# VectorE's order in a place: the block turn of the pair two places back moves ahead of the readings of the new scores

## The chip, the core and the metric

The kernel runs on one core of a Trainium2 chip. Its metric is the device time of one execution in microseconds (us); lower is better. Three runs before the change took 1813.83, 1815.4 and 1820.91 us, a median of 1815.4.

## What is computed

Sixteen independent sequences (batches) of 256 tokens and 256 channels go through two layers. The first layer (L0) is an attention A with 16 heads of 64, from `x` to a context, then a residual and a layer norm. The second layer (L1) is a decoder block: attention B (16 heads of 16) on its own stream, attention C (16 heads of 16) on the context, and a feed-forward net with 1024 hidden channels, each followed by a residual and a layer norm. Everything is float32. Cut to what matters:

```
q, k, v = x @ Wq + bq, ctx @ Wk + bk, ctx @ Wv + bv            # A: 16 heads of 64
p = softmax(where(mask, -1e9, q k^T / 8));  x = LN(p v @ Wo + bo + x)
q, k, v = linear(x), linear(x), linear(x)                       # B: 16 heads of 16, masked
x = LN(x + linear(softmax(q k^T / 4) v))
q, k, v = linear(x), linear(ctx), linear(ctx)                   # C: 16 heads of 16, no mask
x = LN(x + linear(softmax(q k^T / 4) v))
x = LN(x + linear2(relu(linear1(x))))
```

## The kernel before

The work is cut into **pairs** of heads: eight for each of A, B and C, 24 for a batch, 384 in all. Two pairs make a quad. The batches are software-pipelined: one **body** of the program runs attention A of batch n beside B of batch n-1, C of batch n-2 and the feed-forward net of batch n-3. There are seventeen bodies; twelve of them are full (all streams present) and alike, each with 24 **places**, one for each pair: A0 to A5, B0, B1, C0, C1, B2, B3, A6, A7, C2, C3, B4 to B7, C4 to C7. A place is named after the pair whose scores are computed in it.

`Line` and `schedule` write out one list of steps for a body by hand, and every engine walks the same list and does its own part of each step, in that order, with semaphores between engines. The steps of one pair p at place g are:

- `S` at place g: TensorE computes the scores of both heads (`scores`, L773) into two of three rotating PSUM banks. VectorE reads them (`extremes`, L1071): four instructions, two for each head, that add the mask, write `prob` and leave the row extreme in `ext`. This is called **the readings** here. TensorE may compute the scores of the next pair only when the first head of this pair is read, since the banks rotate.
- `X` at place g: ScalarE takes the exponentials in place and their sums (`exps`, L901).
- `R` at place g+1: VectorE takes the reciprocals of the sums (`reciprocals`, L1081), after the readings of pair g+1, and GpSimd multiplies `prob` by them (`normalize`, L1182), two instructions, one for each head.
- `D` at place g+2, for the first pair of each quad in full bodies: VectorE turns `prob` in blocks of 32 by 32 (`turn_blocks`, L1093), two instructions into `blocks`. It waits for GpSimd's product of the same pair. SyncE then writes `blocks` to DRAM with four DMAs (`spill`, L595). This is called **the turn** here.
- `L` at place g+3: SyncE loads the data back into `prob_b`, with keys on the partitions (`load_back`, L602).
- `T0` and `T1` at place g+3, for the second pair of each quad: TensorE transposes `prob` (L797), and ScalarE copies it to `prob_t` (L911).
- `W` four places after the second pair: TensorE multiplies both turned pairs of the quad by the values (`weigh`, L820).

Between these stand the jobs of the place (projections, layer norms and so on, L654 on TensorE). The DMAs of a body are all issued by SyncE in the order of the list, and a wait of one holds back those behind it. Besides `blocks`, they save and spread the keys and queries of B and C (`save_queries`, L578, is one).

At every second place VectorE so far did, in this order: the four readings, the reciprocals of the pair before, the turn of the pair two back, then the jobs.

Of the kernel before, what the change touches and what calls it, by code (L numbers as in the profile page):

```python
# [18 lines left out]
BATCH, TOK, D = 16, 256, 256  # L19
# [20 lines left out]
LAG, BLOCKS = 3, 2  # L40
# [24 lines left out]
class Line:  # L65
# [4 lines left out]
    def __init__(self, steps, carried, blocked):  # L70
        self.steps = steps
        self.pairs = {g - len(carried): (p[1:], b) for g, (p, b) in enumerate(carried)}
        self.blocked = blocked
        self.places = 0

    def score(self, *pair):
        self.pairs[self.places] = pair, (pair[0], pair[1] // 2) in self.blocked
        self.steps.append(("S",) + pair)

    def advance(self, jobs):  # L80


        g, pairs, steps = self.places, self.pairs, self.steps

        def older(back, parity, by_blocks=None):
            pair, blocked = pairs.get(g - back, (None, None))
            return pair if pair and pair[1] % 2 == parity and by_blocks in (None, blocked) else None

        if g - 1 in pairs:
            steps.append(("R",) + pairs[g - 1][0])  # L90
        if older(BLOCKS, 0, True):
            steps.append(("D",) + older(BLOCKS, 0, True))
        if older(BLOCKS + 1, 0, True):
            steps.append(("L",) + older(BLOCKS + 1, 0, True))
        turn = older(LAG, 0, False) or older(LAG, 1)
        if turn:
            steps.append(("T0",) + turn)
        steps.extend(jobs)
        weigh = older(LAG + 1, 1)
        quad = weigh and (weigh[0], weigh[1] // 2, weigh[2])  # L100
        if quad:
            steps.append(("W",) + quad)
        if turn:
            steps.append(("T1",) + turn)
        if g in pairs:
            steps.append(("X",) + pairs[g][0])
        if quad:
            steps.append(("AV",) + quad)
        self.places += 1
# [1125 lines left out]
```

## Time and profile before

| what | value |
|---|---|
| median of three runs | 1815.4 us |
| the profiled execution's own time | 1820.59 us |
| its span in the trace | 1818.4 us |
| TensorE busy | 1714.5 us, 94% |
| VectorE busy | 1270.7 us, 70% |
| ScalarE busy | 1190.7 us, 65% |
| GpSimd busy | 985.4 us, 54% |
| mean granted clock of TensorE | 0.988 of full speed |

PE is TensorE's matmuls, PEld its weight loads, DVE VectorE, ACT ScalarE, POOL GpSimd, SPq SyncE's queue. Busy time is the time with an instruction in execution. The rest of the span of an engine is idle time, and the trace gives what ended each piece of it. Idle time matters only on the engine that sets the end, so the idle time of TensorE is the thing to look at.

### The profile page before, as it was taken

What the parts mean: (1) busy time and instruction counts of PE and PEld (TensorE: products, weight loads), DVE (VectorE), ACT (ScalarE), POOL (GpSimd) and SP (SyncE); (2) the same over time, 40 slices, a digit from 0 to 9 for tenths busy, and PEclk for the clock granted to TensorE, in tenths of its full rate; (3) what the DMA queues carried; (4) which work ended last, traced back from release to release, by engine and by line L of the source; (5) the groups of instructions that cost most, each with busy time, mean ns of one, the idle gap of its engine ahead of it and who ended that gap; (6) DMA issues with size and microseconds to landing.
All of it is one profiled execution on the core that took longest, in us unless ns stands there. A gap on an engine that the chain in (4) does not pass through costs nothing.

```text
span 1818.4 us, 36921 instructions
## 1 busy us (share of the span) xinstructions
PE 1714.5 (94%) x11328; PEld 1284.8 (71%) x11328; DVE 1270.7 (70%) x4778; ACT 1190.7 (65%) x3985; POOL 985.4 (54%) x1014
## 2 busy tenths in 40 slices
PE   8999999999999999999999999999999999998887
PEld 6777677777777777677777767777777777776556
DVE  4465766786768778676877858687786867667763
ACT  4374866667676666767666666776667677566752
POOL 2252745547465564747556464655647465455742
PEclk9999999999999999999999999999999999998899
DMA  7222226685766768576676847668575766613010
GB/s 252 89 97 100 82 79 216 181 279 158 238 192 203 251 172 277 163 249 185 204 250 175 280 134 240 207 192 264 179 253 158 242 214 175 198 65 134 30 58 12
DMA packets 215696, 324.11 MB, mean 178 GB/s; under 512 B 22992, under 2 KB 184144, under 8 KB 207056
## 3 DMA queue, kind: packets, MB, share of 16 engines
q1 hardware_dynamic: 215360, 321.73, 56.3%
q8 instruction: 95, 1.56, 0.4%
q14 instruction: 97, 0.79, 0.1%
q10 hardware_dynamic: 144, 0.03, 0.0%
HBM read 170.68 MB, written 150.99 MB: 177 GB/s over the span
## 4 chain that ended last, share of the span: by engine, by line
PE 77%; DMA 7%; DVE 6%; ACT 5%; SPq 3%; issue 2%; POOL 0%; POOLq 0%; DVEq 0%; ACTq 0%
PE ps_g L654 45%; PE ps_t L797 10%; PE ps_s L773 8%; PE ps_t L820 8%; DMA prob_b<-p_kept 4%; ACT prob L901 3%; DMA p_kept<-blocks 3%; PE ps_av L773 3%; PE ps_av L820 3%; DVE prob L1071 2%; SPq L595 1%; SPq L578 1%; PE ps_g L660 1%; DVE prob_b L1102 1%; DVE blocks L1093 1%
## 5 line engine op out<-in xcount | busy, mean ns | idle before, releaser
L1182 POOL TENSOR_TENSOR prob<-prob,recip 128x512 f32<-128x512 f32 x768 | 788.2, 1048 | 668.4 <-DVE recip L1081 668.1
L901 ACT ACTIVATE prob<-prob,ext 128x256 f32<-128x256 f32 x1536 | 757.2, 499 | 11.9 <-DVE ext L1071 11.5
L911 ACT ACTIVATE prob_t<-ps_t 128x512 f32<-128x512 f32 x384 | 226.4, 594 | 397.2 <-PE ps_t L797 396.5
L797 PE MATMUL ps_t<-ident,prob 128*128 128x128 f32 x1920 | 304.1, 283 | 7.2 <-DVE prob_b L1102 5.4
L901 ACT ACTIVATION_READ_ACCUMULATOR prob<-prob,ext 128x1 f32 x1536 | 295.6, 192 | 0.0
L797 PEld LDWEIGHTS ps_t<-ident,prob 128*128 128x128 f32 x1920 | 216.7, 142 | 93.3 <-issue 49.7
L1071 DVE CUSTOM_DVE_ANT_0 prob<-ps_s,mask_a 128x256 f32<-128x256 f32 x392 | 145.4, 421 | 84.0 <-PE ps_s L773 70.6
L1093 DVE STREAM_TRANSPOSE blocks<-prob 128x512 f32<-128x512 f32 x288 | 183.9, 676 | 3.1 <-POOL prob L1182 2.2
L1071 DVE CUSTOM_DVE_ANT_0 prob<-ps_s,zero 128x256 f32<-128x256 f32 x392 | 144.4, 418 | 47.0 <-PE ps_av L773 39.6
L1071 DVE CUSTOM_DVE_ANT_0 prob<-ps_s,mask_b 128x256 f32<-128x256 f32 x368 | 136.0, 417 | 24.3 <-PE ps_s L773 14.7
L773 PE MATMUL ps_s<-k_ctx,q 64*128 64x256 f32 x784 | 144.8, 402 | 5.5 <-DVE ext L1071 3.1
L654 PE MATMUL ps_g<-wo,k_ctx 128*128 128x256 f32 x512 | 121.0, 392 | 22.6 <-ACT k_ctx L920 21.6
L654 PE MATMUL ps_g<-x_t,wq 128*128 128x256 f32 x512 | 124.3, 386 | 5.8 <-DMA wq<-L_xattn_Wq 5.8
L1071 DVE DVE_READ_ACCUMULATOR2_ANT ext<- 128x1 f32 x1536 | 126.7, 82 | 0.0
L654 PEld LDWEIGHTS ps_g<-wo,k_ctx 128*128 128x128 f32 x512 | 97.2, 194 | 40.5 <-issue 26.1
L654 PE MATMUL ps_g<-c_t,wk 128*128 128x256 f32 x512 | 125.6, 388 | 0.0
L654 PE MATMUL ps_g<-x_t,wl 128*128 128x256 f32 x512 | 123.1, 384 | 1.2 <-ACT x_t L880 1.2
L654 PE MATMUL ps_g<-wv,c_t 128*128 128x256 f32 x512 | 121.0, 379 | 0.0
L654 PE MATMUL ps_g<-wl,h_t 128*128 128x256 f32 x512 | 116.8, 383 | 2.0 <-issue 2.0
L773 PEld LDWEIGHTS ps_s<-k_ctx,q 64*128 64x128 f32 x784 | 87.5, 186 | 32.6 <-issue 28.9
L654 PEld LDWEIGHTS ps_g<-x_t,wq 128*128 128x128 f32 x512 | 94.9, 192 | 19.4 <-issue 6.4
L654 PEld LDWEIGHTS ps_g<-wl,h_t 128*128 128x128 f32 x512 | 96.2, 192 | 14.9 <-issue 2.7
(104 smaller groups left out, 2967.7 us busy)
## 6 DMA issues: line engine op xcount, KB each, us to landing
p_kept<-blocks SPq DMA_DIRECT2D x576, 128.0 KB, 2.5
prob_b<-p_kept SPq DMA_DIRECT2D x144, 512.0 KB, 3.4
k_parts_C<-k_hl SPq DMA_DIRECT2D x64, 256.0 KB, 3.1
k_parts_B<-k_hl SPq DMA_DIRECT2D x64, 256.0 KB, 3.0
q_parts_B<-q_hl SPq DMA_DIRECT2D x64, 256.0 KB, 3.4
k_B<-k_parts_B SPq DMA_DIRECT2D x16, 1024.0 KB, 7.4
q_B<-q_parts_B SPq DMA_DIRECT2D x16, 1024.0 KB, 7.2
q_parts_C<-k_hl SPq DMA_DIRECT2D x64, 256.0 KB, 4.9
```

The source lines that it names most:

```text
L578: sp.dma_start(q_parts[s][:, part].rearrange("e r c t -> (r c) e t"), parts[:, part // 2]).then_inc(q_saved[s], 16)
L595: sp.dma_start(by_key[q], blocks[q * SLOT:(q + 1) * SLOT, :, :]).then_inc(spilled, 16)
L654: last = nc.tensor.matmul(out, lhs[i], rhs[i], start=i == 0, stop=i == n - 1)
L660: last = nc.tensor.transpose(ps[:, d, t * P:(t + 1) * P], src[:, t, d * P:(d + 1) * P], ident[:, :])
L773: last = nc.tensor.matmul(two(score_bank(body, step, e))[:, t, :], q[r, t * P:(t + 1) * P], k[r], start=True, stop=True)
L797: last = nc.tensor.transpose(two(ps_t[e])[:, kt, qt * P:(qt + 1) * P], src[:, e, qt, kt * P:(kt + 1) * P], ident[:, :])
L820: return nc.tensor.matmul(out, w, turned_pair, start=kt == 0, stop=kt == TT - 1, **tile)
L901: last = nc.scalar.activation(tile, tile, ACT.Exp, bias=ext[:, slot, e, t:t + 1], scale=-1.0, accum_out=sums[:, slot, e, t:t + 1])
L911: nc.scalar.activation(prob_t[:, e], two(ps_t[e]), ACT.Copy).then_inc(copied_second, 1)
L1071: last = nc.vector.tensor_tensor_reduce(out=prob[:, slot, e, t, :], in0=two(score_bank(body, step, e))[:, t, :], in1=mask, scale=-SCALE[s] ...
L1093: last = nc.vector.transpose(out[:, kt], src[:, kt])
L1182: nc.gpsimd.tensor_tensor(rows, rows, recip[:, slot, e].unsqueeze(2) .to_broadcast([P, TT, TOK]), ALU.mult).then_inc(normed[s], 1)
```

## The change

The step `D` is put at the start of its place, ahead of `S`, where it stood behind `S` and `R` before. So VectorE, at every second place of the full bodies (144 times in all), does the turn of the pair two places back first, then the four readings and the reciprocals. Nothing is added or removed, and no wait differs.

```diff
+    def begin(self):
+
+        if self.begun == self.places:
+            self.begun += 1
+            if self.older(BLOCKS, 0, True):
+                self.steps.append(("D",) + self.older(BLOCKS, 0, True))
 
     def score(self, *pair):
+        self.begin()
         self.pairs[self.places] = pair, (pair[0], pair[1] // 2) in self.blocked
         self.steps.append(("S",) + pair)
 
     def advance(self, jobs):
...
+        g, pairs, steps, older = self.places, self.pairs, self.steps, self.older
+        self.begin()
         if g - 1 in pairs:
             steps.append(("R",) + pairs[g - 1][0])
-        if older(BLOCKS, 0, True):
-            steps.append(("D",) + older(BLOCKS, 0, True))
         if older(BLOCKS + 1, 0, True):
             steps.append(("L",) + older(BLOCKS + 1, 0, True))
```

The helper `older`, a local function before, becomes a method that does the same.

The order of instructions on TensorE, ScalarE, GpSimd and SyncE is the same as before; only VectorE's differs. Here is VectorE at place C6 of a full body, before. `ISA prob,ext<-...` is a reading, with a short instruction behind it that stores its extreme.

```order
L983 TENSOR_TENSOR q<-ps_g,columns 128x512
L1071 ISA prob,ext<-ps_av,zero 128x256
L1071 ISA ext 128x1
L1071 ISA prob,ext<-ps_av,zero 128x256
L1071 ISA ext 128x1
L1071 ISA prob,ext<-ps_s,zero 128x256
L1071 ISA ext 128x1
L1071 ISA prob,ext<-ps_s,zero 128x256
L1071 ISA ext 128x1
L1081 RECIPROCAL recip<-sums 128x4
L1093 STREAM_TRANSPOSE blocks<-prob 128x4x4x32 x2
L983 TENSOR_TENSOR q<-ps_g,columns 128x512
```

And VectorE at the same place of the changed kernel, whose lines are six higher:

```order
L989 TENSOR_TENSOR q<-ps_g,columns 128x512
L1099 STREAM_TRANSPOSE blocks<-prob 128x4x4x32 x2
L1077 ISA prob,ext<-ps_av,zero 128x256
L1077 ISA ext 128x1
L1077 ISA prob,ext<-ps_av,zero 128x256
L1077 ISA ext 128x1
L1077 ISA prob,ext<-ps_s,zero 128x256
L1077 ISA ext 128x1
L1077 ISA prob,ext<-ps_s,zero 128x256
L1077 ISA ext 128x1
L1087 RECIPROCAL recip<-sums 128x4
L989 TENSOR_TENSOR q<-ps_g,columns 128x512
```

The turn of C4 has moved ahead of the four readings of C6's scores and the reciprocals of C5; the copy of a `q` projection ahead and the one behind stayed. At place A4 VectorE has this before, with a copy of values and an output of C ahead:

```order
L986 COPY v<-ps_g 128x2x256
L1114 SCALAR_TENSOR_TENSOR ctx_C<-ps_t,own,ctx_C 128x256
L1071 ISA prob,ext<-ps_av,mask_a 128x256
L1071 ISA ext 128x1
L1071 ISA prob,ext<-ps_av,mask_a 128x256
L1071 ISA ext 128x1
L1071 ISA prob,ext<-ps_s,mask_a 128x256
L1071 ISA ext 128x1
L1071 ISA prob,ext<-ps_s,mask_a 128x256
L1071 ISA ext 128x1
L1081 RECIPROCAL recip<-sums 128x4
L1093 STREAM_TRANSPOSE blocks<-prob 128x4x4x32 x2
```

and this in the changed kernel:

```order
L992 COPY v<-ps_g 128x2x256
L1120 SCALAR_TENSOR_TENSOR ctx_C<-ps_t,own,ctx_C 128x256
L1099 STREAM_TRANSPOSE blocks<-prob 128x4x4x32 x2
L1077 ISA prob,ext<-ps_av,mask_a 128x256
L1077 ISA ext 128x1
L1077 ISA prob,ext<-ps_av,mask_a 128x256
L1077 ISA ext 128x1
L1077 ISA prob,ext<-ps_s,mask_a 128x256
L1077 ISA ext 128x1
L1077 ISA prob,ext<-ps_s,mask_a 128x256
L1077 ISA ext 128x1
L1087 RECIPROCAL recip<-sums 128x4
```

Here the turn of A2 now follows the output of C directly.

## Rows read from the trace of the kernel before

**Rows 1.** The page: busy time, share of the span and instructions of each engine.

```profile
PE 1714.5 (94%) x11328; PEld 1284.8 (71%) x11328; DVE 1270.7 (70%) x4778; ACT 1190.7 (65%) x3985; POOL 985.4 (54%) x1014
```

**Rows 2.** One full body: busy time (instructions) of each engine, clock, DMA.

```profile
600.00:705.60 105.60, 101.38 (x680) 75.95 (x678) 78.65 (x298) 74.17 (x249) 60.87 (x63) 1.00 0.69 214
```

**Rows 3.** Waits, TensorE's and VectorE's: us in total, times, longest.

```profile
PE ps_g L654 <- ACT k_ctx L920: 21.6, 13, 1.7
PE ps_s L773 <- DVE ext L1071: 20.0, 23, 2.3
PE ps_t L820 <- DMA prob_b<-p_kept: 13.7, 12, 2.5
...
DVE blocks L1093 <- POOL prob L1182: 2.2, 12, 0.2
```

**Rows 4.** Groups by line: A's weighted product, busy, mean ns, idle before.

```profile
L820 PE MATMUL ps_t<-prob_b,v 128*64 128x256 f32 x384 | 52.9, 396 | 17.0 <-DMA prob_b<-p_kept 12.6 <-issue 3.9 <-ACT prob_t L911 0.4
```

**Rows 5.** Timeline of VectorE at place C6: start, us, instruction, idle before.

```profile
683.71 0.42 DVE L1071 CUSTOM_DVE_ANT_0 prob<-ps_av,zero 128x256 f32<-128x256 f32 x1 [0.27 <-PE ps_s L773]
...
684.06 0.42 DVE L1071 CUSTOM_DVE_ANT_0 prob<-ps_av,zero 128x256 f32<-128x256 f32 x1
...
685.18 1.27 DVE L1093 STREAM_TRANSPOSE blocks<-prob 128x512 f32<-128x512 f32 x2
...
686.96 0.90 DVE L1047 TENSOR_SCALAR res_ln<-res_ln,mv_ln,rstd_ln 128x256 f32<-128x256 f32 x2
```

**Rows 6.** Timeline of GpSimd at place C5: the product of C4.

```profile
682.94 2.04 POOL L1182 TENSOR_TENSOR prob<-prob,recip 128x512 f32<-128x512 f32 x2 [1.53 <-DVE recip L1081]
```

**Rows 7.** Timeline of VectorE: a turn with readings right behind it.

```profile
636.38 1.27 DVE L1093 STREAM_TRANSPOSE blocks<-prob 128x512 f32<-128x512 f32 x2
637.57 0.39 DVE L1071 CUSTOM_DVE_ANT_0 prob<-ps_s,mask_b 128x256 f32<-128x256 f32 x1
```

**Rows 8.** Timeline: A7's second reading, and TensorE's scores of C2.

```profile
648.08 0.42 DVE L1071 CUSTOM_DVE_ANT_0 prob<-ps_av,mask_a 128x256 f32<-128x256 f32 x1
...
648.65 0.35 PE L773 MATMUL ps_s<-k_C,q_C 64*128 64x256 f32 x1
```

**Rows 9.** Timeline of TensorE at place C7: its scores.

```profile
686.25 0.38 PE L773 MATMUL ps_s<-k_C,q_C 64*128 64x256 f32 x1
```

**Rows 10.** Timeline: the turn at place C2, and TensorE's scores of C3.

```profile
651.49 0.71 DVE L1093 STREAM_TRANSPOSE blocks<-prob 128x512 f32<-128x512 f32 x1 [0.18 <-POOL prob L1182]
...
653.57 0.51 PE L773 MATMUL ps_s<-k_C,q_C 64*128 64x256 f32 x4
```

**Rows 11.** Timeline of ScalarE and TensorE at places B5 and B6.

```profile
662.48 0.51 ACT L901 ACTIVATE prob<-prob,ext 128x256 f32<-128x256 f32 x1
...
667.38 0.89 PE L654 MATMUL ps_g<-wo,k_ctx 128*128 128x256 f32 x3 [1.72 <-ACT k_ctx L920]
```

**Rows 12.** Timeline of VectorE and GpSimd: a layer norm beside a product.

```profile
614.64 1.43 DVE L1047 TENSOR_SCALAR res_ln<-res_ln,mv_ln,rstd_ln 128x256 f32<-128x256 f32 x2
...
614.80 2.17 POOL L1182 TENSOR_TENSOR prob<-prob,recip 128x512 f32<-128x512 f32 x2 [1.72 <-DVE recip L1081]
```

**Rows 13.** Timeline of VectorE and GpSimd at places A3 and A4.

```profile
606.44 0.48 DVE L1114 SCALAR_TENSOR_TENSOR ctx_C<-ps_t,own,ctx_C 128x256 f32<-128x256 f32 x1 [0.34 <-PE ps_t L820]
607.58 0.42 DVE L1071 CUSTOM_DVE_ANT_0 prob<-ps_av,mask_a 128x256 f32<-128x256 f32 x1 [0.65 <-PE ps_s L773]
...
609.05 1.28 DVE L1093 STREAM_TRANSPOSE blocks<-prob 128x512 f32<-128x512 f32 x2
...
603.54 2.04 POOL L1182 TENSOR_TENSOR prob<-prob,recip 128x512 f32<-128x512 f32 x2 [3.99 <-DVE recip L1081]
```

**Rows 14.** Timeline of SyncE's queue from place A4, and TensorE at place B1.

```profile
607.35 2.55 SPq L578 DMA_DIRECT2D q_parts_C<-k_hl  x4
610.35 3.09 SPq L595 DMA_DIRECT2D p_kept<-blocks  x4
...
623.10 0.44 PE L820 MATMUL ps_t<-prob_b,v 128*64 128x256 f32 x2 [1.74 <-DMA prob_b<-p_kept]
```

More of the change, by code:

```diff
@@ L73, in __init__, with older @@
         self.blocked = blocked
-        self.places = 0
+        self.places = self.begun = 0
+    def older(self, back, parity=None, by_blocks=None):
+        pair, blocked = self.pairs.get(self.places - back, (None, None))
+        return pair if pair and parity in (None, pair[1] % 2) and by_blocks in (None, blocked) else None
+    def begin(self):
[3 more added lines that the diff above has]
+                self.steps.append(("D",) + self.older(BLOCKS, 0, True))
     def score(self, *pair):
+        self.begin()
         self.pairs[self.places] = pair, (pair[0], pair[1] // 2) in self.blocked
@@ L80, in advance @@
     def advance(self, jobs):
[L83 to L87, printed above, removed]
+        g, pairs, steps, older = self.places, self.pairs, self.steps, self.older
+        self.begin()
         if g - 1 in pairs:
             steps.append(("R",) + pairs[g - 1][0])
-        if older(BLOCKS, 0, True):
-            steps.append(("D",) + older(BLOCKS, 0, True))
         if older(BLOCKS + 1, 0, True):
```

## The prediction

> **What bounds the kernel now.** The page first: TensorE is busy 1714.5 us of a span of 1818.4, the others 54 to 70% [rows 1]. So a change on VectorE counts only where TensorE comes to wait more, or less. A full body is the unit to look at: it takes 105.6 us, TensorE is busy in 101.38 of them at full granted clock, and so has 4.2 us of idle time [rows 2]. Twelve bodies are full and alike, and only they contain turns in blocks; the idle time at the start and the end of the kernel is out of reach. The view of waits then shows what TensorE waited for: the copy of A's output by ScalarE, 21.6 us in 13 times, the readings by VectorE, 20.0 us, and turned pairs on their way from DRAM, 13.7 us [rows 3]. Of that last wait 12.6 us are ahead of the products of A [rows 4]. In the example body it is the wait at place B1, 1.74 us [rows 14], and the one for ScalarE is 1.72 us at place B6 [rows 11]. The first is what an earlier turn could shorten. The timelines of single places give the rest.
>
> **What the change moves, and what it costs.** Nothing is added; 144 turns of 1.27 us change places with four readings and a reciprocal. Two opposite effects follow, and both are read place by place. (a) The turn, and so its four DMAs, can start earlier. (b) The readings start later, by the turn, and by whatever VectorE now waits for GpSimd's product of the pair to be turned. Today the readings cover that wait: it is 2.2 us in 12 times [rows 3]. Behind the readings queue the reciprocals, GpSimd's next product, ScalarE's exponentials and, above all, TensorE's next scores, which need a bank that the first head's readings free.
>
> *Place C6, a loss.* GpSimd ends the product of C4 at 682.94 + 2.04 = 684.98 [rows 6]. VectorE starts its readings at 683.71 and the turn at 685.18 [rows 5], so today it waits for nothing there. Turned round, it is idle until 684.98 and the turn starts at about 685.02. A reading right behind a turn starts 637.57 - 636.38 = 1.19 after the turn's start [rows 7], so at 686.21 rather than at 683.71. The second reading ends 684.06 + 0.42 - 683.71 = 0.77 after the start of the first [rows 5], at 686.98. TensorE's scores follow such an end by 648.65 - 648.50 = 0.15, as at the change from A7 to C2, where they wait for it today [rows 8]. So the scores of C7 start at 687.13, where they stand at 686.25 now [rows 9]: 0.88 later. TensorE is strictly in order and has no idle time ahead of these scores, so it stands still. The product of C4 can't come earlier: its reciprocals are released by ScalarE's exponentials, not by VectorE's order. All twelve bodies repeat this spacing to within 0.15 us (one stands in the rows), so the term is 12 x 0.88 = 10.6 us. That it is given back later needs an idle time of TensorE whose cause doesn't move with it, and both that I found (B1 and B6) hang on chains that start at TensorE's own work.
>
> *Place C2, a small loss.* The turn of A6 waits for GpSimd already [rows 10], and keeps its start at 651.49. The readings go from ahead of it to 651.49 + 1.19 = 652.68; the second ends at 653.45 and the scores of C3 can start at 653.60, against 653.57 now [rows 10]: 0.03, or 0.4 us for 12 bodies. That closeness is the danger of this place: the readings there are over 3 us later.
>
> *The other places.* At C0, B2 and A6 VectorE waits for scores long enough for the turn to fit in ahead. At A0, A2, B4, B6 and C4 the readings come 0.6 to 1.7 us later, by the same working an estimate, inside the distance to the next scores except for some 0.1 at C4, which the wait at C6 swallows. B0 delays TensorE's scores of B1 by about 0.2 us, just ahead of the wait for DRAM at B1, which covers it. They are counted at nothing.
>
> *Place A4, the gain.* The turn of A2 feeds the product at B1. VectorE is free at 606.92 and GpSimd's product ended at 605.58, while the turn starts at 609.05 after readings that began at 607.58 [rows 13]. So the turn can start 2.1 us earlier and end at about 608.2. But SyncE is still issuing four DMAs of C's queries, from 607.35 for 2.55 us, to 609.90, and the turn's DMAs start at 610.35 today [rows 14]. They can come forward by 0.45 us at most, not 2.1. The wait at B1 is 12.6 / 12 = 1.05 us in the mean [rows 4], and bodies differ in it from nothing to 2.5 us [rows 3]. The bounds are 0 (the data of the queries is ahead of them on the DMA engines anyway) and the whole 12.6 us. The nearest row is SyncE's own 0.45; with eight bodies that wait longer than this and little in the others it makes 4.2 us, which I take.
>
> *Sum.* 10.6 + 0.4 - 4.2 = 6.8 us slower, with bounds of 11.0 - 12.6 = -1.6 and +11.0. The profiled execution took 1820.6 and would take 1827.4. It lies 5.2 above the median of the runs, so the forecast on their scale is 1815.4 + 6.8 = 1822.2 us.
>
> **A rule weighed.** Ahead of the change the layer norm at C6 (two instructions) takes 0.90 us, overlapping the end of a product of GpSimd by less than half [rows 5]; the same pair of instructions, started with a product beside it, takes 1.43, and that product 2.17 rather than 2.04 [rows 12]. At C6 the reciprocals now come directly ahead of a `q` copy and this norm, so GpSimd's product runs beside it and the pair would take the longer time, 0.53 more. The Trainium skill, "SBUF — State Buffer", section "Who interferes with whom", says that a single-input copy or scalar operation of VectorE in its two-port mode and a GpSimd instruction exclude each other for their whole length; the trace agrees with its 1.43. By the page alone each instruction could wait for a whole product; by the row it is 0.53. With either left off the path the sum stays. The delay would fall on C7's readings, where about 1.1 us are left before TensorE needs them for A0; it is a rival below.
>
> **The rivals.**
> 1. *The turn's DMAs gain nothing* at A4, as the DMA engines are the limit there. For it: SyncE's issues take 3.09 us for the four [rows 14], long for such small transfers. The losses then stand alone: +11.0, 1826.4 us.
> 2. *The delay from C2 reaches ScalarE.* From C2 on VectorE has little idle time, and each of C2, B4 pushes work back; B4's exponentials start at 662.48, and the copy that ends TensorE's 1.72 us at B6 hangs on them [rows 11]. By my working the reading that they need keeps some 0.9 us. It decides when the readings of B4 come more than this beyond my estimate; for 1 us more it costs 12 us: 1822 + 12 = 1834 us.
> 3. *The port*: the norm's 0.53 us come onto the path in each body: +6.4, so 1828.6 us. Against it speaks the 1.1 us of distance.
> 4. *Faster.* The turn's earlier DMAs empty SyncE's queue and the DMA engines ahead of A4, so that the wait at B1 vanishes (-12.6), and C6's product of GpSimd comes early enough for no wait. It decides if the product of C4 ends by 684.1, 0.9 earlier. 1815.4 - 12.6 = 1802.8 us. Against it: ScalarE times that product.
> 5. *Nothing reaches TensorE*, because the scores of C7 have a cover that I don't see and SyncE gains nothing: 1815.4 us.
>
> **How the numbers follow.** Chances: the forecast 0.47 (its own range 1815 to 1825), rival 1 0.13, rival 2 0.13, rival 3 0.05, rival 4 0.14, rival 5 0.08. The predicted time is the forecast's, 1822. The range of 1809 to 1833 leaves out rival 4 and half of rival 2, 0.2. A measurement of this kernel can tell about 0.5%, or 9 us, from no change. Forecast and rival 5 lie within it: 0.55. Slower are rivals 1 to 3, 0.31; faster is rival 4, 0.14.
>
> **What the profile of the changed kernel would show.** TensorE's waits for the readings grow from 20.0 by about 10 us in 12 more times, all ahead of the scores of C7. The turn's waits for GpSimd grow from 2.2 us to some 100, as most turns would now wait, many of them where VectorE waited for scores before. The wait for DRAM ahead of A's products falls from 12.6 to 8 or 9. The wait of 1.72 at B6 stays in length. A full body takes about 0.6 us more than now. I am wrong if the scores of C7 start without a wait, if the wait at B6 grows, or if the wait at B1 goes altogether.

## The result, and the profile after

The changed kernel takes 1831.16 us, the median of four runs (1829.46 to 1832.26), and the kernel before took 1815.5 beside it on the same chip. The ratio is 1.008, with a 95% interval of 1.0058 to 1.0103: slower by 15.7 us, or 0.8%. That is more than twice the sum of 6.8 us, and beyond the 0.5% that the likeliest case stayed within. It is inside the predicted range, near its upper end of 1833, and that is partly luck: the range reached so far up to leave room for half of rival 2, which did not happen. The profiled execution took 1829.46 us, 1.7 below its median, while that of before lay 5.1 above its own. So the two spans, 1827.2 and 1818.4, differ by 8.8 us only, and the places below tell more than the spans do.

The page, busy time of each engine, to be read against [rows 1]:

```profile
PE 1712.1 (94%) x11328; PEld 1281.0 (70%) x11328; DVE 1289.6 (71%) x4778; ACT 1197.6 (66%) x3985; POOL 985.6 (54%) x1014
```

TensorE does the same work. VectorE is busy 18.9 us longer with the same 4778 instructions; the prediction had only 0.53 us a body of it, or 6.4 us, in its rival 3, and the last section comes back to it. The view of waits, TensorE's and VectorE's (us in total, times, longest), against [rows 3]:

```profile
PE ps_s L779 <- DVE ext L1077: 29.4, 39, 2.3
...
PE ps_g L660 <- ACT k_ctx L926: 16.2, 13, 1.3
...
PE ps_t L826 <- DMA prob_b<-p_kept: 13.2, 11, 2.0
PE ps_t L826 <- DVE v L992: 9.6, 12, 0.9
...
DVE blocks L1099 <- POOL prob L1188: 105.2, 75, 2.2
...
DVE blocks L1099 <- DMA p_kept<-blocks: 27.8, 15, 4.2
```

Four things are to be seen. TensorE's waits for the readings grew by 9.4 us, in 16 more times. The wait for turned pairs from DRAM did not fall. A wait of 0.8 us in every body is new (`v`, at place B5), and the one for ScalarE at B6 fell by 5.4. VectorE's turns now wait for GpSimd 105.2 us, and 27.8 more for an earlier turn's four DMAs to have read the tile `blocks`. The group of A's weighted product by lines (busy, mean ns, idle before), against [rows 4]:

```profile
L826 PE MATMUL ps_t<-prob_b,v 128*64 128x256 f32 x384 | 52.0, 391 | 22.8 <-DMA prob_b<-p_kept 13.2 <-DVE v L992 9.6
```

The place C6 in the same body as [rows 5], VectorE first (start, us, instruction, idle before):

```profile
682.89 0.18 DVE L1087 RECIPROCAL recip<-sums 128x4 f32<-128x4 f32 x1 [0.75 <-ACT prob L907]
682.99 0.66 DVE L989 TENSOR_TENSOR q<-ps_g,columns 128x512 f32<-128x512 f32 x1
685.22 1.31 DVE L1099 STREAM_TRANSPOSE blocks<-prob 128x512 f32<-128x512 f32 x2 [1.58 <-POOL prob L1188]
686.45 0.39 DVE L1077 CUSTOM_DVE_ANT_0 prob<-ps_av,zero 128x256 f32<-128x256 f32 x1
...
686.77 0.42 DVE L1077 CUSTOM_DVE_ANT_0 prob<-ps_av,zero 128x256 f32<-128x256 f32 x1
...
688.47 1.82 DVE L1053 TENSOR_SCALAR res_ln<-res_ln,mv_ln,rstd_ln 128x256 f32<-128x256 f32 x2
```

GpSimd in the same stretch, against [rows 6]:

```profile
683.15 2.04 POOL L1188 TENSOR_TENSOR prob<-prob,recip 128x512 f32<-128x512 f32 x2 [0.34 <-DVE recip L1087]
688.06 2.09 POOL L1188 TENSOR_TENSOR prob<-prob,recip 128x512 f32<-128x512 f32 x2 [2.87 <-DVE recip L1087]
```

And TensorE, against [rows 9]: the scores of C6, and those of C7.

```profile
683.42 0.38 PE L779 MATMUL ps_s<-k_C,q_C 64*128 64x256 f32 x1
...
687.35 0.35 PE L779 MATMUL ps_s<-k_C,q_C 64*128 64x256 f32 x1 [0.67 <-DVE ext L1077]
```

The product ends at 683.15 + 2.04 = 685.19, and the turn starts 0.03 later, after 1.58 us of idle time. The second reading ends at 687.19, and TensorE's scores of C7 follow 0.16 behind it, after standing still for 0.67. This is the predicted chain, link by link.

Since bodies drift against each other, the best measure of a place is the time from TensorE's scores there to its scores at the next place. At C6 it is 687.35 - 683.41 = 3.94 here (the bank `ps_av`'s scores start at 683.41). The table gives medians over the twelve full bodies (for B1 the mean), worked out from the timelines in this way; places that aren't in it moved by less than 0.03.

| place | before | after | difference |
|---|---|---|---|
| A2 | 5.98 | 6.15 | +0.17 |
| B0 | 4.15 | 4.33 | +0.18 |
| B1 (mean) | 5.50 | 5.38 | -0.12 |
| C2 | 4.91 | 4.95 | +0.04 |
| B5 | 2.73 | 3.17 | +0.44 |
| B6 | 6.87 | 6.43 | -0.44 |
| C4 | 3.18 | 3.33 | +0.15 |
| C6 | 3.19 | 3.93 | +0.74 |

B5 and B6 cancel in these medians. C6, C4, A2, B0 and C2 together are 1.28 us a body, or 12 x 1.28 = 15.4 us, beside the measured 15.7. That the two are so close is in part luck, as medians leave out what only some bodies have: the body as a whole grew by 0.87 us in the mean, 10.4 us for twelve, because B1 is shorter and because the profile of before has spells at a lower clock that the changed kernel's has not (last section). B1's mean is the one that also moves between executions of the same kernel: 5.50 here, 5.27 in another profile of before.

### The profile page after: what moved, and what is told of

It is laid out like the page before. It is cut to its first block, busy times and chain, and to the rows that moved or that the text cites. A ratio compares the mean times of both kernels' runs of the same rounds, so it can differ in the third digit from the quotient of the medians.

```text
span 1827.2 us, 36921 instructions
## 1 busy us (share of the span) xinstructions
PE 1712.1 (94%) x11328; PEld 1281.0 (70%) x11328; DVE 1289.6 (71%) x4778; ACT 1197.6 (66%) x3985; POOL 985.6 (54%) x1014
## 3 DMA queue, kind: packets, MB, share of 16 engines
q8 instruction: 95, 1.56, 0.3%
## 4 chain that ended last, share of the span: by engine, by line
PE 64%; DVE 9%; DMA 8%; ACT 7%; SPq 5%; issue 4%; POOL 3%; DVEq 0%; POOLq 0%
PE ps_g L660 38%; PE ps_t L803 8%; PE ps_s L779 6%; PE ps_t L826 6%; ACT prob L907 4%; DMA p_kept<-blocks 4%; DVE prob L1077 4%; DMA prob_b<-p_kept 3%; PE ps_av L826 3%; POOL prob L1188 3%; SPq L584 2%; PE ps_av L779 2%; SPq L601 2%; DVE res_ln L1053 1%; ACT prob_t L917 1%
## 5 line engine op out<-in xcount | busy, mean ns | idle before, releaser
L1099 DVE STREAM_TRANSPOSE blocks<-prob 128x512 f32<-128x512 f32 x288 | 187.4, 688 | 134.8 <-POOL prob L1188 105.2
L660 PEld LDWEIGHTS ps_g<-c_t,wk 128*128 128x128 f32 x512 | 92.8, 190 | 17.9 <-issue 4.0
```

Of the source, the lines that this page charges most:

```text
L660: last = nc.tensor.matmul(out, lhs[i], rhs[i], start=i == 0, stop=i == n - 1)
L1099: last = nc.vector.transpose(out[:, kt], src[:, kt])
```

## The experiments

In all of them a list says at which places the turn goes first; at the others it stays behind the readings and the reciprocals. They ran in three groups, each on one chip with 27 to 35 runs of the kernel before beside it; these spread from 1804 to 1830 us. One profile of a kernel can therefore lie several us from its median, and verdicts rest on the ratios. A ratio and its 95% interval come from all executions beside one another, not from the two medians, and can differ from the medians' quotient by 0.2%.

### C6 alone, all but C6, A4 alone, and nothing

These take the prediction's sum apart.

**Turn first at C6 only.**

```
 def score(self, *pair):
+    if pair[:2] in {("C", 6)}:
+        self.begin()
 ...
+        self.begin()     # in advance, behind the R step
```

> Only place C6 of the twelve full bodies has the turn ahead of the readings; all other places are as before. Theory (the loss is TensorE standing still for the first head's readings at C6, which now queue behind a turn that waits for GpSimd): the scores of C7 start 0.88 us later than before in each body, so about 10 us in all, 1825 to 1826 us. Rival (the loss comes from the DMAs that the earlier turns issue, and C6 is covered): within 2 us of before, 1814 to 1818 us.

Measured: 1823.9 us beside 1812.92, a ratio of 1.0061 (1.0043 to 1.008), so 11.0 us. TensorE's waits:

```profile
PE ps_s L781 <- DVE ext L1079: 31.5, 36, 2.3
...
PE ps_t L828 <- DMA prob_b<-p_kept: 10.6, 9, 1.6
```

The wait for the readings is 11.5 us above [rows 3]. C6's interval is 4.07, while C4 and A2 stand as before (3.19 and 5.98). One place of twelve makes more than two thirds of the loss.

**Turn first everywhere but at C6.**

```
+TURN_FIRST = every turn place except ("C", 6)
```

> All places but C6 have the turn first. Theory: of the 15.7 us that the change costs about 10 are gone, so 1819 to 1822 us, the rest being small waits at A2, B0, C2 and C4 (0.04 to 0.18 us in a body each). Rival (DMAs of the earlier turns collide): 1828 us or more, nearly as slow as the whole change.

Measured: 1811.95 us beside 1812.92, ratio 0.999 (0.9972 to 1.0008). The loss is gone, and with it more than the 10 us expected (1819 to 1822); waits of TensorE:

```profile
PE ps_s L781 <- DVE ext L1079: 20.4, 24, 2.3
...
PE ps_t L828 <- DMA prob_b<-p_kept: 6.0, 5, 2.2
```

The readings cost what they cost before, and the wait for DRAM is 6.0, half of it. C4, B0 and C2 still take 3.33, 4.33 and 4.95: their loss, 0.37 us a body or 4.4 us, belongs to their own turns. Two things pay for it: the DRAM wait that is saved, and a clock that does not fall in any of its twelve bodies, as in the change itself (last section). A2 takes 5.98, as with C6 alone; its 0.17 needs both kinds of turn.

**Turn first at A4 only.**

```
+TURN_FIRST = {("A", 4)}
```

> Only place A4 has the turn first, the one place where I saw a gain. Theory (SyncE is still issuing the four query DMAs of C, so that the turn's own DMAs can start only 0.45 us earlier): 0 to 4 us faster than before, 1811 to 1815 us. Rival (the 2.1 us by which the turn starts earlier reach the product of B1): 8 to 12 us faster, 1803 to 1807 us.

Measured: 1815.14 us, ratio 1.0001 (0.9981 to 1.0021); the predicted gain of 4.2 us, 0.23%, lies outside of this interval, if not by much (0.9977 against 0.9981). Its wait row, which is to be read with the next kernel's:

```profile
PE ps_t L828 <- DMA prob_b<-p_kept: 8.2, 8, 3.5
```

**The kernel before once more, without an edit.**

> The kernel before, unchanged, as a second profile: how much of the wait of 12.6 us for data from DRAM ahead of A's products belongs to the one execution that was profiled (1820.6 us, 5 above the median). Theory: the time is 1815 us and this wait is nearer 7 than 13 us. Rival: the wait is the same and the 5 us lie elsewhere.

Measured: 1817.21 us, ratio 1.0003 (0.9976 to 1.003). So the same kernel gave 10.8 us where [rows 3] have 13.7, and the 8.2 above is no proof of a gain:

```profile
PE ps_t L820 <- DMA prob_b<-p_kept: 10.8, 9, 2.8
```

### The turn between the heads

If the loss at C6 is that the first head's bank comes free late, reading that head ahead of the turn must remove it.

```
 def score(self, *pair):
-    self.begin()
     self.steps.append(("S",) + pair)      # the first head's two readings
+    self.begin()                          # the turn
+    self.steps.append(("S2",) + pair)     # the second head's
```

> At every turn place the turn stands between the readings of the first and of the second head, so that the bank which TensorE waits for is freed before the turn's wait for GpSimd, and the turn still starts earlier than before the change. Theory (the loss is the bank, held by the first head's readings behind the turn): the scores of C7 start 3.19 us after those of C6, as before, B0, C2 and C4 lose nothing either, and the time is 8 to 16 us below the whole change's, 0.990 to 0.997 of before. Rival (the later reciprocals, products and exponentials are what costs at C6): these are as late as in the whole change, so it stays at 1.005 or more.

Measured: 1821.12 us beside 1815.91, ratio 1.0022 (0.9996 to 1.0048), which lies between the two expectations. VectorE at C6 of the example body:

```profile
685.66 0.42 DVE L1079 CUSTOM_DVE_ANT_0 prob<-ps_av,zero 128x256 f32<-128x256 f32 x1
...
686.62 1.30 DVE L1101 STREAM_TRANSPOSE blocks<-prob 128x512 f32<-128x512 f32 x2 [0.53 <-POOL prob L1190]
687.85 0.39 DVE L1079 CUSTOM_DVE_ANT_0 prob<-ps_s,zero 128x256 f32<-128x256 f32 x1
```

TensorE's scores of C7 start at 687.85 here, which is 3.18 after those of C6 (684.67) and without a wait, as before the change. The intervals at C4, A2 and B0 are those of before too, and the wait for the readings is 19.1 us. So the bank of the first head is what TensorE waited for at C6. The expected gain on the kernel before (0.990 to 0.997) did not come, though: the wait for DRAM is 12.5 us, as long as it was.

### SyncE's query saves moved behind the turn's DMAs

The earlier turn of A4 did not bring its DMAs forward. Medians over the bodies, in us after TensorE's scores of A4:

| | before | after |
|---|---|---|
| turn starts | 2.75 | 0.72 |
| SyncE's last query save issued | 4.04 | 4.13 |
| the turn's first DMA issued | 4.14 | 4.20 |
| its four DMAs landed | 10.26 | 10.28 |
| the load back landed | 16.19 | 16.46 |

The turn is 2.0 us earlier and its DMAs not at all. (When they land also moves between executions: at 9.52 in the second profile of before, at 10.24 in the repeat of the change.) SyncE's queue from A4 in the body of [rows 14], and TensorE at B1:

```profile
608.32 2.58 SPq L584 DMA_DIRECT2D q_parts_C<-k_hl  x4
611.01 3.64 SPq L601 DMA_DIRECT2D p_kept<-blocks  x4
```
```profile
623.31 1.08 PE L826 MATMUL ps_t<-prob_b,v 128*64 128x256 f32 x8 [0.79 <-DMA prob_b<-p_kept]
```

The saves end at 610.90 and the turn's DMAs follow at 611.01. The turn had ended at 609.18. Before, the two stood 0.45 apart in this body, and by the median only 0.1: I had taken the gap of one body for that of twelve. The next kernels put the saves behind:

```
-        ("A", 3): [job("k", 2), dma("save q", "C"), job("v", 1)],
-        ("A", 4): [dma("q", "C"), job("oc"), job("vs")],
-        ("A", 5): [ln("ln2")],
+        ("A", 3): [job("k", 2), job("v", 1)],
+        ("A", 4): [dma("save q", "C"), job("oc"), job("vs")],
+        ("A", 5): [dma("q", "C"), ln("ln2")],
```

**The whole change, with the saves later.**

> The whole change, and SyncE issues the four DMAs that save C's queries behind the turn's DMAs of place A4, not ahead of them, and the spread of these queries one place later, behind the load back. Theory (SyncE's order kept the earlier turn at A4 from gaining): the turn's data is back before the product at B1 needs it, the wait of 13.2 us ahead of A's products falls below 4 us, and the time is 8 to 12 us below the whole change's. Rival (the DMA engines are the limit at A4, whatever SyncE's order): the wait stays above 9 us and the time within 3 us of the whole change's.

Measured: 1827.42 us beside 1815.91, ratio 1.006 (1.0037 to 1.0082). SyncE's queue:

```profile
612.43 2.14 SPq L601 DMA_DIRECT2D p_kept<-blocks  x4
614.61 2.83 SPq L584 DMA_DIRECT2D q_parts_C<-k_hl  x4
```

The turn's DMAs are issued 1.92 after A4's scores, landed at 6.96 rather than 10.28, and there is no wait for DRAM ahead of A's products any more. So the saves did hold them; whether by SyncE's order or by their own transfers, the kernel before with this edit tells below. Of the 13.2 us less came back than expected: the ratio went from 1.008 to 1.006. TensorE now waits 2.9 us in all ahead of C0's scores, which need the queries, and 2.3 us ahead of C1's for the readings (C0 takes 3.45 where it took 3.18), and C6, C4, A2 and B0 cost what they did (3.93, 3.33, 6.14, 4.33).

**The turn between the heads, with the saves later.**

> Both of the other two edits: the turn between the two heads' readings, and C's query saves behind the turn's DMAs. Theory: both losses and the wait for DRAM go, a full body takes 105.2 to 105.5 us, and the time is 0.985 to 0.992 of before. Rival: the wait for DRAM remains and it is no better than the split alone.

Measured: 1815.26 us, ratio 0.9984 (0.9962 to 1.0007): no wait for DRAM ahead of A's products, none of the losses at the places, and a time that can't be told from before. What stands in the place of the DRAM wait is this row:

```profile
PE ps_s L780 <- issue: 9.3, 10, 1.5
```

Of it 8.5 us are ahead of C0's scores. The view names no releaser, but these scores start 0.09 us after C's queries have landed in eleven of the twelve bodies, where the kernel before has 3.1 us or more between the two. The turn between the heads starts 1.97 us after A4's scores, and so the saves behind it are issued only from 5.13, where the change with this edit has 4.20.

**Before, with the saves later.**

> The kernel before, with C's query saves behind the turn's DMAs of A4, and the turn still last. Theory (the saves, not the turn's place, are what holds the data at A4 back): the turn ends 4.0 us after the scores of A4 start, as SyncE ends the saves today, so the turn's DMAs start at the same time as before but have the DMA engines to themselves; the wait at B1 falls from about 11 us in all to under 4, and C0 waits longer for the queries, as these start 3 us later; net within 5 us of before. Rival: the wait at B1 stays.

Measured: 1817.1 us beside 1812.86, ratio 1.0045 (1.0018 to 1.0071). The wait for DRAM is gone here as well, though the turn is where it was: its first DMA is issued at 4.05 after A4's scores, as before (4.14), but the four have landed at 7.92 rather than at 10.26 (9.52 in the second profile of before). So the saves' own transfers held the turn's data by 1.6 to 2.3 us, whatever the time at which SyncE came to it. An earlier turn is not needed to take the wait at B1 away.

The kernel is slower all the same. Its turn starts at 2.75, so that the queries' saves are issued from 5.87, where they are from 4.20 with the turn first, and the wait moves on to the queries:

```profile
PE ps_s L773 <- issue: 11.8, 10, 2.4
```

Of this 10.9 us are ahead of C0's scores, in ten of twelve bodies: as much as the wait at B1 was. That explains why nothing is gained, not why 4 us are lost. Its profiled body is not longer than that of before (106.45 against 106.81 in the mean); three of its twelve executions, of 1829.8 to 1830.6 us, have a mean granted clock of 0.985 where the others have 0.986 to 0.992. What slowed them stays open.

### The places that cost something left out

**Turn first at the eight places other than B0, C2, C4 and C6.**

```
+TURN_FIRST = {A0, A2, A4, C0, B2, A6, B4, B6}
```

> The turn goes first at the eight places A0, A2, A4, C0, B2, A6, B4 and B6, and stays last at B0, C2, C4 and C6, the four whose scores to the next place grew when the turn moved. Theory: TensorE loses nothing at any place, so against all but C6 it gains the 0.18 + 0.04 + 0.15 us of a body, 4 us in all, and is 0.993 to 0.998 of before. Rival (the earlier turns at B0 to C4 helped something): no faster than all but C6, 0.999 or more.

Measured: 1811.95 us beside 1815.91, ratio 0.9972 (0.9944 to 1.0). That is as expected, if the interval only just reaches 1. All places stand as before, and the wait for DRAM is lower than in any kernel with the saves in their place except for the one without C6:

```profile
PE ps_t L828 <- DMA prob_b<-p_kept: 6.6, 9, 1.3
```

**The same eight, and between the heads at the other four.**

```
+BETWEEN = {B0, C2, C4, C6}
```

> The turn goes first at the eight places that lose nothing by it, and stands between the readings of the two heads at B0, C2, C4 and C6. Theory: no place takes longer than before, as with the eight alone, and the turns at the other four gain nothing that TensorE waits for, so it is within 3 us of the eight alone, 0.995 to 0.999 of before. Rival (every earlier turn empties SyncE's queue for A4): clearly faster than the eight alone, the wait ahead of A's products under 4 us.

Measured: 1828.12 us beside 1812.86, ratio 1.0083 (1.0057 to 1.011). This missed its expectation badly. It is as slow as the change itself, with C6 at 3.19, as before. Waits of TensorE, and the worst one's place:

```profile
PE ps_s L784 <- DVE ext L1083: 21.4, 25, 2.3
...
PE ps_t L831 <- DMA prob_b<-p_kept: 18.0, 12, 2.2
```
```profile
627.54 1.79 PE L831 MATMUL ps_t<-prob_b,v 128*64 128x256 f32 x8 [1.98 <-DMA prob_b<-p_kept]
```

A second effect of the late places is seen here: the wait for DRAM is 18.0 us, 17.8 of it at B1, and A2 takes 6.30. What differs from the eight-place kernel is nothing but the turn between the heads at four places, so these four cause it, though TensorE doesn't wait there. The traces suggest a path. VectorE comes to A0 late, and there it makes the parts of B's keys and queries (`k_hl`) that SyncE has to save ahead of the next DMAs. The lag is the start of the first such part after TensorE's scores of A0, the median over the bodies; the waits are those at B1 over eleven bodies:

| kernel | lag at A0 | waits at B1 |
|---|---|---|
| before; again | 5.68; 5.68 | 11.4; 10.3 |
| A4 only | 5.68 | 7.8 |
| all but C6 | 5.85 | 6.1 |
| eight places | 5.85 | 5.0 |
| C6 only | 6.28 | 10.6 |
| between the heads, all places | 6.66 | 11.6 |
| the change; again | 7.19; 7.18 | 13.0; 10.5 |
| eight, and four between | 7.35 | 17.8 |

Kernels with many early turns in A and little lag (5.85) wait 5 to 6 us, and those with both wait 10.5 to 17.8. So early turns seem to lower this wait, and the lag to take it back; two profiles of one kernel differ by 1.1 and 2.5 us in it. That the lag itself is the cause is not shown; no kernel here changes it alone. With four between, the turn's first DMA at A4 is issued 4.61 after the scores and the load back lands at 16.72, against 4.13 and 15.59 with the eight alone; but the change, with nearly the same lag, has 4.20 and 16.46.

**The eight places, with the saves later.** Both edits together:

> The eight places with the turn first, and C's query saves behind the turn's DMAs of A4. Theory: the wait at B1 goes, as in the whole change with that edit, but the queries come back later and C0's scores wait for them (0.3 to 0.8 us in a body), so a full body takes 105.3 to 105.9 us and the time is 0.991 to 0.997 of before. Rival: C0's wait takes all of the gain, and it is no faster than the eight alone.

Measured: 1808.45 us beside 1812.86, ratio 0.9974 (0.9956 to 0.9992), the only interval of these kernels wholly below 1, and by little. TensorE's waits for the readings are 22.9 us and none is left for DRAM ahead of A's products; the second row holds 2.0 us of waiting for the queries ahead of C0's scores:

```profile
PE ps_s L781 <- DVE ext L1079: 22.9, 32, 2.3
PE ps_s L781 <- issue: 2.7, 3, 1.5
```

Against the eight alone (0.9972) no gain can be seen, so the rival of this expectation, no faster than the eight alone, is what the ratios show. Against the kernel before with the saves later (1.0045, on the same chip in the same group) it is 8.7 us faster, and the wait ahead of C0's scores is shorter by 8.9 (2.0 against 10.9). So with the saves later the worth of the earlier turn at A4 is, by these rows, not in its own DMAs but in the query saves that can follow it sooner; no run has A4 alone with that edit.

**The change once more.**

> The whole change once more, beside the others of this job: how stable its ratio of 1.008 is. Theory: a body has the waits at C6, A2, B0, C2 and C4 again (0.74, 0.17, 0.18, 0.04, 0.15 us) and the ratio is between 1.006 and 1.010.

Measured: 1831.7 us beside 1812.86, ratio 1.0104 (1.0085 to 1.0123). The places repeat (C6 3.93, C4 3.33, A2 6.14, B0 4.33), and its wait for DRAM is 11.7.

## Why the prediction was right about the loss at C6 and wrong about the gain at A4

**C6, +0.88 a body: right.** The interval grew by 0.74 there, the wait seen by TensorE is 0.67, and with C6 alone the kernel loses 11.0 us where the term was 10.6. In the full change C4 takes 0.15 of it ahead. Splitting the heads, which leaves the first head's bank as it was, removes it.

**C2, +0.03: right,** at 0.04. Rival 2, a delay from C2 that makes the wait at B6 longer, did not come: that wait became shorter. A delay from C2 did reach TensorE, but at B5 (below).

**A4, -4.2: this step failed.** It took SyncE's gap of 0.45 us from one body and gave it to eight. The median gap was 0.1, and the turn's DMAs landed at 10.28 instead of 10.26. My rival 1 had the right result, nothing gained, and a good part of the reason: it named the DMA engines as the limit. With the saves behind, the turn's DMAs land 3.3 us earlier in the changed kernel, and 1.6 to 2.3 us earlier in the kernel before, where they are issued no sooner than they were. So half or more of the delay was the saves' transfers, and only the rest SyncE's order. The wait for DRAM ahead of A's products is 13.2 us, or 11.7 in the repeat, against 12.6 and 10.5 before. With this gain gone the sum is rival 1's +11.0, and most of the rest of the 15.7 is the next point.

**The other places, counted at nothing: failed too, at B0 and A2.** B0 +0.18 and A2 +0.17 are 4.2 us over twelve bodies. B0's 0.2 and C4's 0.1 were in the working; I let B1's wait cover the one and C6's the other. C4's is inside the 0.88 indeed (0.74 + 0.15 = 0.89). B0's is not covered: the wait for DRAM at B1 did not shrink by it. That this is because a later VectorE makes later saves, so that the cover moved along, is my reading and not shown. A2's 0.17 wasn't seen at all. TensorE waits there for a layer norm's result, which is ready 1.54 us after A2's scores start in the example body, where it was at 0.04; the product that needs it starts 0.15 later, at 1.69 rather than 1.56. It appears only in kernels whose lag at A0 is above 7 us (6.15 and 6.14 for the change and its repeat, 6.14 for the change with the saves later, 6.30 for the kernel with four between), not with a lag of 6.66 or less (5.98). The sum from the measured terms is 0.74 + 0.15 + 0.18 + 0.17 + 0.04 = 1.28 a body, where the prediction had 0.88 + 0.03 - 0.35 = 0.56.

**The port, rival 3, was understated.** The norm at C6 took 1.82 us rather than the 1.43 of [rows 12], and it did not stop there: the mask's conversion behind it and the turn at A0 came late too.

```profile
692.05 1.11 DVE L980 TENSOR_SCALAR mask_a<-mask_u 128x512 bf16<-128x512 uint8 x1
694.09 1.31 DVE L1099 STREAM_TRANSPOSE blocks<-prob 128x512 f32<-128x512 f32 x2 [0.93 <-POOL prob L1188]
```

Before, that conversion read:

```profile
690.15 0.57 DVE L974 TENSOR_SCALAR mask_a<-mask_u 128x512 bf16<-128x512 uint8 x1
```

It had taken half as long. C7's readings had the distance that I had given them, and C7's interval stayed (3.95 and 3.94), so the price of 6.4 us at C7 was rightly refused. What I missed is that VectorE carried the delay on, through A0, to A2. The port is one part of that delay: with C6 alone, which has both longer times, the lag at A0 is 6.28 against 5.68, and in the change it is 7.19.

**B5 and B6.** I said that the wait of 1.72 at B6 [rows 11] would stay. It became 1.28, as a new one of 0.79 stands ahead of it at B5, where TensorE needs the copy of `v` that VectorE makes behind B4's turn. The turn first at B4 is not enough for that: the kernels with the eight places have it and keep B5 at 2.73. Only those with C2's turn ahead of both heads as well have the new wait, so it is read as VectorE's delay from C2 on; no kernel has C2's turn first by itself:

```profile
663.33 1.08 PE L826 MATMUL ps_t<-prob_b,v 128*64 128x256 f32 x8 [0.79 <-DVE v L992]
...
667.58 1.75 PE L660 MATMUL ps_g<-wo,k_ctx 128*128 128x256 f32 x7 [1.28 <-ACT k_ctx L926]
```

In intervals that is +0.44 and -0.44: time that is lost ahead of a wait for something with its own clock is given back in it. This is the cover that I had refused to C6 rightly, and never looked for at B5. By the medians it costs nothing; the last section shows that it does something for the clock.

**The signs in the profile.** The waits for readings grew by 9.4 us (10 forecast), and the turn's waits for GpSimd to 105.2 (about 100 forecast). The body grew by 0.87 in the mean, 106.81 to 107.68, where 0.6 was forecast; the sum of the changed places' medians is 1.28, as the profile of before held longer waits and three spells at the lower clock (below). The DRAM wait was to fall to 8 or 9 and did not. The chance of 0.31 for slower was too low: the gain at A4 and the two places counted at nothing (B0 and A2) all erred the same way.

## What to carry to other kernels

Before moving an instruction ahead of others in an in-order queue, compare the end of what it waits for with the start of what it passes: where the releaser ends later than the readings start, all that stands behind waits for it, and the part that frees a shared bank should go first. For the gain, follow the released work into the next queue and take the gap there over all repetitions, as an earlier producer buys nothing while that queue, or the transfers ahead, are busy with something else. A small delay hidden by a wait is hidden only if that wait's own chain doesn't hang on the delayed engine. When a wait is gone and the time is not, look for the next wait behind it: here the one for turned pairs at B1 became one for queries at C0. Keep the edit at the places where it is free. The eight places give 0.28% by their ratio, with an interval that just reaches 1, and the saves later on top of them 0.26%, so no gain of the second edit can be seen.

## What the runs showed of the hardware

**VectorE beside GpSimd.** At C6 the two norm instructions of 128x256 took 0.72 us in the one body before that had no product beside them (at 898.32), 0.90 where the end of a product overlapped the first of them [rows 5], 1.43 elsewhere with a product started beside them [rows 12], and 1.82 with products beside both, in the change, in C6 alone and in every kernel with the turn between the heads at C6. The conversion of the mask took 0.57 and 1.11. The differences at C6, 0.92 and 0.54, make 12 x 1.46 = 17.5 us, most of the 18.9 us of busy time that came without a new instruction. The products took 2.04 to 2.22 us for two. The Trainium skill, "SBUF — State Buffer", section "Who interferes with whom", says that an instruction in the two-port mode and one of GpSimd shut each other out for their whole length; the trace agrees in kind, as the pair took 1.82 - 0.72 = 1.10 us longer than with no product beside it, about the length of one product (1.04 to 1.09), and each of its instructions ends 0.15 us after the product that runs beside it. The turns themselves took 1.27 us for two before and 1.31 after.

**The granted clock.** TensorE's clock fell from 2.4 GHz to its lower level, 1.2 GHz, three times in the full bodies of the profile of before and not once in those of the changed kernel. One such stretch, before, then after (us of each engine, granted clock, DMA share, GB/s):

```profile
451.00:459.00 8.00, 6.28 (x26) 4.94 (x27) 6.13 (x16) 2.98 (x11) 4.20 (x4) 0.79 0.86 287
```
```profile
451.00:459.00 8.00, 6.72 (x38) 5.49 (x38) 6.78 (x20) 4.17 (x15) 3.99 (x4) 1.00 0.82 256
```

Ahead of the fall at 454.5 TensorE had waited 1.72 us at B6; the one at 1048.4 stands at the end of a wait of 2.46 at B1, and the third, at 1519.5, is at B6 again. All 24 falls in the full bodies of the fourteen profiles stand beside one such wait, of 1.71 to 3.47 us, most of them just behind it. After the change the wait at B6 is cut in two, 0.79 and 1.28. In the four profiles that have it so (the change twice, the change with the saves later, all but C6) none of 48 bodies has a fall at B6; in the ten others, with 1.72 in one piece, 13 of 120 have. A B6 with a fall took 8.55 instead of 6.87, 1.7 us more. All executions taken together agree, most of which have no profile: their mean granted clock is 0.990 to 0.992 for these four and 0.988 to 0.989 for all others. What that is worth can be seen in the kernel before: in its 91 executions of the three groups, those at 0.992 or more took 1803.9 to 1809.4 us and those at 0.986 or less 1814.6 to 1830.0. So the 15.7 us of the change are a net figure, in which a steadier clock hides some of the cost: an estimate for the falls at B6 alone is 12 x 13/120 x 1.7 = 2.2 us an execution. In the kernel with four turns between the heads, with its waits of about 2 us at B1, there were six falls:

```profile
627.00:632.00 5.00, 4.46 (x25) 2.56 (x26) 1.60 (x3) 2.33 (x9) 3.63 (x4) 0.66 0.48 155
```

Five of them are at B1, where a place without a fall takes 4.2 to 4.3 us and its wait; with a fall it took 1.3 to 1.7 more, 7.7 us in the five. That is one part of why this kernel is slower than its waits alone explain, and the falls are one part of why single executions of one kernel lie up to 26 us apart.
